# First attention of a ten-stage kernel: mask inside the position table, units ordered by head pairs, q on ScalarE, blank matmuls at the start, late waits first

**Profile.** The page is one execution under the profiler, slowest core; times in us unless marked ns, Lnnn a source line. Parts: engine busy times, 40 slices in busy tenths (PEclk is TensorE's granted clock), DMA queues, the critical chain, the costliest instruction groups (busy, mean ns, idle before and its releaser), DMA issues.

```text
span 427.7 us, 11848 instructions
## 1 busy us (share of the span) xinstructions
PE 289.1 (68%) x3268; PEld 221.9 (52%) x3273; DVE 261.3 (61%) x2309; ACT 211.4 (49%) x1169; POOL 21.1 (5%) x38
## 2 busy tenths in 40 slices
PE   3799889999856666665566666655666666556663
PEld 1466347643545555555555555555555555555552
DVE  2975554645356666666666666666666666666665
ACT  1687253263555454545455455555555555555552
POOL 7920000000000000000000000000000000000000
PEclk9999999889975555555555555555555555555555
DMA  7500000000000000000000000000000000000000
GB/s 301 214 3 2 0 0 2 0 2 0 0 3 2 0 0 0 0 0 0 0 0 0 0 0 0 0 0 0 0 0 0 0 0 0 0 0 0 0 0 12
DMA packets 2828, 5.78 MB, mean 14 GB/s; under 512 B 1408, under 2 KB 1792, under 8 KB 2816
## 3 DMA queue, kind: packets, MB, share of 16 engines
q1 hardware_dynamic: 2384, 4.55, 2.8%
q10 hardware_dynamic: 432, 1.08, 0.7%
HBM read 5.50 MB, written 0.13 MB: 13 GB/s over the span
## 4 chain that ended last, share of the span: by engine, by line
ACT 38%; PE 37%; DVE 13%; issue 8%; POOL 2%; DMA 1%; SPq 0%; ACTq 0%; DVEq 0%; POOLq 0%
PE bank L659 18%; ACT bank L380 17%; ACT go L374 11%; ACT gi L368 8%; DVE ha L933 6%; DVE terms_a L933 4%; PE bank L591 2%; POOL bias L233 2%; PE bank L439 2%; PE bank L419 2%; PE bank L428 2%; PE bank L391 2%; DMA bnd<-in_bands 1%; PE bank L603 1%; PE bank L552 1%
## 5 line engine op out<-in xcount | busy, mean ns | idle before, releaser
L659 PE MATMUL bank<-ha,vparts 128*128 128x1 f16 x1536 | 95.9, 169 | 118.0 <-DVE ha L933 118.0
L659 PEld LDWEIGHTS bank<-ha,vparts 128*128 128x128 f16 x1536 | 75.0, 107 | 140.9 <-DVE ha L933 140.9
L368 ACT ACTIVATE gi<-bank 128x1 f32<-128x1 f32 x256 | 43.8, 171 | 152.2 <-PE bank L659 152.2
L930 DVE TENSOR_SCALAR go<-go 128x1 f32<-128x1 f32 x256 | 39.4, 154 | 72.4 <-ACT go L374 72.4
L380 ACT ACTIVATE bank<-bank,hc,gi 128x2 f32<-128x2 f32 x256 | 83.5, 326 | 0.0
L659 PE MATMUL bank<-hb,vparts 128*128 128x1 f16 x768 | 69.5, 165 | 0.0
L933 DVE CUSTOM_DVE_ANT_0 terms_a<-bank,go 128x3 f32<-128x3 f32 x256 | 41.3, 161 | 29.5 <-ACT bank L380 0.2
L655 PE MATMUL bank<-x,w5s 128*128 (+1 forms) x198 | 55.7, 357 | 0.2 <-DVE x L769 0.2
L468 PE MATMUL bank<-ones,w5s 128*128 128x8 f32 x198 | 55.4, 354 | 0.0
L939 DVE SCALAR_TENSOR_TENSOR cell<-bank,gi,hc 128x1 f32<-128x1 f32 x256 | 54.7, 214 | 0.0
L659 PEld LDWEIGHTS bank<-hb,vparts 128*128 128x128 f16 x768 | 53.9, 104 | 0.0
(11 more groups left out here) (215 smaller groups left out, 301.1 us busy)
## 6 DMA issues: line engine op xcount, KB each, us to landing
w3s<-in_w SPq DMA_DIRECT2D x1, 804.0 KB, 10.5
ltr<-in_later SPq DMA_DIRECT2D x1, 709.0 KB, 7.7
bias<-in_positions ACTq DMA_DIRECT2D x1, 704.0 KB, 5.4
bias<-in_positions SPq DMA_DIRECT2D x1, 704.0 KB, 6.5
w2s<-in_w SPq DMA_DIRECT2D x1, 640.0 KB, 9.0
w5s<-in_w SPq DMA_DIRECT2D x1, 576.0 KB, 11.4
w0s<-in_w ACTq DMA_DIRECT2D x1, 336.0 KB, 4.0
w1s<-in_w SPq DMA_DIRECT2D x1, 256.0 KB, 7.9
```

The source lines that it names most:

```text
L368: act.activation(gi[:], bank[pre + 1][:, at:at + 1], ACT.Sigmoid, scale=1.0 / PRE)
L659: return mm(bank[3 * parity + k][:, at:at + 1], vparts[:, part, k], h, start=False, stop=False, skip_group_check=True)
L930: ts(go[:, two, 3:4], o, -1.0, None, ALU.mult).then_inc(on("minus_o"), 1)
```

**Old kernel.**

| what | value |
|---|---|
| device time, median of 3 (lowest to highest) | 431.09 us (429.8 to 431.19) |
| time of the profiled execution | 429.53 us |
| its span | 427.7 us |
| PE busy in the span | 289.1 us (68%) |
| DVE busy | 261.3 us (61%) |
| ACT busy | 211.4 us (49%) |
| POOL busy | 21.1 us (5%) |
| end of the last value matmul of the first attention | about 43.4 us |
| PE busy from 20.00 to 43.50 us | 23.22 us |

**Reference program.**

```python
qkv = x @ qkv_w + qkv_b
q, kk, v = jnp.split(qkv, 3, axis=-1)          # 8 heads of 8
q = q.reshape(B, H, W, NH, hd) * scale
attn = einsum(q, kn) + bias                    # kn, vn: the 7 x 7 neighbours of each position
a = softmax(attn over the 49 neighbours)
out = einsum(a, vn).reshape(B, H, W, C) @ proj_w + proj_b
gate = sigmoid(relu(x @ g1_w + g1_b) @ g2_w + g2_b)
y = layer_norm(x + out * gate)
```

**Change tried.** The mask is laid into the position table on the host (-1e30 outside the window), so the mask tensor (176 KB) and the 16 POOL operations go, and the sign of q changes. The table comes in four DMAs, one for each head pair, all on SP's queue. Units run pair by pair. q is made on ACT (two operations) instead of DVE, k is multiplied before q, the first two masked copies of k are made straight out of PSUM, the other six between the units. POOL sets the blank tile early and PE runs five blank matmuls before its first real work. One bias addition (`of[:, 0]`) moves into the unit loop. Where an instruction of PE has several waits, the one that ends last is now written first, in nine places of later stages.

```diff
-        UNITS = [(b, qt, pair) for qt in range(HALVES) for b in range(B) for pair in range(HEADS // 2)]
+        UNITS = [(b, qt, pair) for pair in range(HEADS // 2) for qt in range(HALVES) for b in range(B)]
+        PER_PAIR = HALVES * B
 ... SP
-            sp.dma_start(bnd[:], bands).then_inc(on("bands_in"), 16)
-            sp.dma_start(bias[:, 1], positions[:, 1]).then_inc(on("bias_in1"), 16)
+            for pair in range(HEADS // 2):
+                sp.dma_start(rel[:, pair], positions[:, pair]).then_inc(on("rel_in%d" % pair), 16)
 ... POOL
+            pool.memset(epsc[:, 0:1], 1e-5).then_inc(on("eps_set"), 1)
+            pool.memset(epsc[:, 1:2], 1e-3).then_inc(on("eps_set"), 1)
+            pool.memset(blank[:], 0.0).then_inc(on("blank_set"), 1)
             pool.memset(q0[:], 0.0).then_inc(on("q0_zero"), 1)
...
-            for qt in range(HALVES):
-                pool.wait_ge(on("bias_in%d" % qt), 16)
-                if qt == 0:
-                    pool.wait_ge(on("bands_in"), 16)
-                for h in range(HEADS):
-                    pool.tensor_tensor(bias[:, qt, h], c("band")[:, qt * KEYS:(qt + 1) * KEYS], bias[:, qt, h],
-                                       ALU.subtract).then_inc(on("bias_ready"), 1)
 ... ACT
-            act.dma_start(bias[:, 0], positions[:, 0]).then_inc(on("bias_in0"), 16)
+            act.wait_ge(on("eps_set"), 1)
+            ask_table(ACT.Tanh)
+            act.wait_ge(on("q0_mm"), 1)
+            act.wait_ge(on("q0_zero"), 1)
+            act.wait_ge(on("bq0s"), 1)
+            for b in range(B):
+                r = slice(b * C, (b + 1) * C)
+                act.activation(q0[r, b], bank[0][r, 0:N], ACT.Identity, scale=HD ** -0.5,
+                               bias=bq0s[r]).then_inc(on("q0"), 1)
 ... PE
+            pe.wait_ge(on("blank_set"), 1)
+            keep_clock(bank[1], WARM_UP)                  # WARM_UP = 5
+            pe.wait_ge(on("const_in"), 16)
             pe.wait_ge(on("x_in"), 16 * HALVES)
-            pe.wait_ge(on("const_in"), 16)
...
+            mm(bank[5][:, 0:N], cols(w0s, W0, "k"), xf[:], start=True, stop=True).then_inc(on("k0_mm"), 1)
             mm(bank[0][:, 0:N], cols(w0s, W0, "q"), xf[:], start=True, stop=True).then_inc(on("q0_mm"), 1)
-            mm(bank[1][:, 0:N], cols(w0s, W0, "k"), xf[:], start=True, stop=True).then_inc(on("k0_mm"), 1)
...
                 if u >= 4:
                     pe.wait_ge(on("neg_max"), 2 * (u - 3))
-                else:
+                if u % PER_PAIR == 0:
                     pe.wait_ge(on("km"), 2 * pair + 2)
...
+            pe.wait_ge(on("gst"), 1)
             pe.wait_ge(on("later_in"), 16)
-            pe.wait_ge(on("gst"), 1)
 ... (the same swap ahead of eight more matmuls of the later stages)
 ... DVE
+            ts(bq0s[:], v("bq0"), HD ** -0.5, None, ALU.mult).then_inc(on("bq0s"), 1)
...
-            dve.wait_ge(on("q0_mm"), 1)
-            dve.wait_ge(on("q0_zero"), 1)
-            for b in range(B):
-                r = slice(b * C, (b + 1) * C)
-                ts(q0[r, b], bank[0][r, 0:N], v("bq0")[r], -(HD ** -0.5), ALU.add, ALU.mult).then_inc(on("q0"), 1)
+            def masked_k(h):
+                head = c("heads")[:, h:h + 1]
+                if h < 2:
+                    m = ts(km[:, h], bank[5][:, 0:N], v("bk0"), head, ALU.add, ALU.mult)
+                else:
+                    m = ts(km[:, h], k0[:], head, None, ALU.mult)
+                m.then_inc(on("km"), 1)
             dve.wait_ge(on("k0_mm"), 1)
-            link(ts(k0[:], bank[1][:, 0:N], v("bk0"), None, ALU.add))
-            for h in range(HEADS):
-                ts(km[:, h], k0[:], c("heads")[:, h:h + 1], None, ALU.mult).then_inc(on("km"), 1)
+            for h in range(2):
+                masked_k(h)
+            ts(k0[:], bank[5][:, 0:N], v("bk0"), None, ALU.add).then_inc(on("k0"), 1)
...
-                                             bias[:, qt, 2 * pair + h], 1.0, 3.0e38, ALU.add, ALU.min,
+                                             rel[:, pair, qt, h], -1.0, 3.0e38, ALU.add, ALU.min,
...
+                if u % PER_PAIR < 2 and u // PER_PAIR < HEADS // 2 - 1:
+                    if u == 0:
+                        dve.wait_ge(on("k0"), 1)
+                    masked_k(2 * (u // PER_PAIR) + 2 + u % PER_PAIR)
```

More of the change, by code:

```diff
@@ L42 @@
 GATES = "gio"
+OUTSIDE = -1.0e30
+WARM_UP = 5
 CONST = dict(ident=P, centre=P, means=B, heads=HEADS)
-BANDS = dict(band=HALVES * KEYS)
 LATER = dict(group=P, eighths=B, dup0=P, diff=P, iota=E, onehot=E * P)
@@ L70, in cols, with build @@
     raise KeyError(name)
-def build(nc, x, const, bands, later, vec, positions, w0, w1, w2, w3, w4, w5, out):
+def build(nc, x, const, later, vec, positions, w0, w1, w2, w3, w4, w5, out):
     with ExitStack() as ctx:
@@ L89, in build @@
         xtm = sb("xtm", [P, HALVES, B, C])
-        cst, bnd, ltr = sb("cst", [P, width(CONST)]), sb("bnd", [P, width(BANDS)]), sb("ltr", [P, width(LATER)])
+        cst, ltr = sb("cst", [P, width(CONST)]), sb("ltr", [P, width(LATER)])
         vcs = sb("vcs", [P, width(VECS)])
@@ L93, in build @@
         w3s, w4s, w5s = sb("w3s", [P, width(W3)]), sb("w4s", [P, width(W4)]), sb("w5s", [P, width(W5)])
-        bias = sb("bias", [P, HALVES, HEADS, KEYS])
+        rel = sb("rel", [P, HEADS // 2, HALVES, 2, KEYS])
         def c(name):
-            for tile, columns in ((cst, CONST), (bnd, BANDS), (ltr, LATER)):
+            for tile, columns in ((cst, CONST), (ltr, LATER)):
                 if name in columns:
@@ L110, in build @@
         g1 = sb("g1", [32, N])
-        g2bh = sb("g2bh", [P, 1])
+        g2bh, bq0s = sb("g2bh", [P, 1]), sb("bq0s", [P, 1])
         gate = sb("gate", [P, N])
@@ L216, in _ @@
         def _(pool):
+            pool.memset(epsc[:, 0:1], 1e-5).then_inc(on("eps_set"), 1)
+            pool.memset(epsc[:, 1:2], 1e-3).then_inc(on("eps_set"), 1)
+            pool.memset(blank[:], 0.0).then_inc(on("blank_set"), 1)
             pool.memset(q0[:], 0.0).then_inc(on("q0_zero"), 1)
             pool.memset(vch[:], 0.0).then_inc(on("vch_zero"), 1)
-            pool.memset(blank[:], 0.0).then_inc(on("blank_set"), 1)
             pool.memset(kp[:], 0.0).then_inc(on("kpad_zero"), 1)
@@ L224, in _ @@
             pool.memset(ones[:], 1.0).then_inc(on("ones_set"), 1)
-            pool.memset(epsc[:, 0:1], 1e-5).then_inc(on("eps_set"), 1)
-            pool.memset(epsc[:, 1:2], 1e-3).then_inc(on("eps_set"), 1)
-            for qt in range(HALVES):
-                pool.wait_ge(on("bias_in%d" % qt), 16)
-                if qt == 0:
-                    pool.wait_ge(on("bands_in"), 16)
-                for h in range(HEADS):
-                    pool.tensor_tensor(bias[:, qt, h], c("band")[:, qt * KEYS:(qt + 1) * KEYS], bias[:, qt, h],
-                                       ALU.subtract).then_inc(on("bias_ready"), 1)
             pool.wait_ge(on("const_in"), 16)
@@ L268, in _ @@
             act.activation(g1[:], bank[3][0:32, 0:N], ACT.Relu, bias=v("g1b")[0:32]).then_inc(on("g1_ready"), 1)
+            act.wait_ge(on("v0_mm"), 4)
             act.wait_ge(on("vch_zero"), 1)
-            act.wait_ge(on("v0_mm"), 4)
             act.activation(vch[:, :, :, 0:HD].rearrange("p a h d -> p (a h) d"),
@@ L398, in _ @@
                   .then_inc(on("x_turned"), 1)
+            pe.wait_ge(on("xf"), 1)
             pe.wait_ge(on("w0_in"), 16)
-            pe.wait_ge(on("xf"), 1)
+            mm(bank[5][:, 0:N], cols(w0s, W0, "k"), xf[:], start=True, stop=True).then_inc(on("k0_mm"), 1)
             mm(bank[0][:, 0:N], cols(w0s, W0, "q"), xf[:], start=True, stop=True).then_inc(on("q0_mm"), 1)
-            mm(bank[1][:, 0:N], cols(w0s, W0, "k"), xf[:], start=True, stop=True).then_inc(on("k0_mm"), 1)
             mm(bank[3][0:32, 0:N], cols(w0s, W0, "g1"), xf[:], start=True, stop=True).then_inc(on("g1_mm"), 1)
@@ L425, in turn @@
                     pe.wait_ge(on("pt_ready"), u - 1)
+                if u == 1:
+                    pe.wait_ge(on("k0"), 1)
                 for h in range(2):
@@ L452, in _ @@
                     turn(u - 3)
-                if u == 5:
+                if u == 5 + NU // 2:
                     pe.wait_ge(on("gateh"), 1)
@@ L456, in _ @@
                     values(u - 5)
-            pe.wait_ge(on("blank_set"), 1)
             keep_clock(bank[4], 3)
@@ L497, in _ @@
             keep_clock(bank[1], 4)
+            pe.wait_ge(on("gst"), 1)
             pe.wait_ge(on("later_in"), 16)
-            pe.wait_ge(on("gst"), 1)
             mm(bank[2][:, 0:2], c("group"), gst[:], start=True, stop=True).then_inc(on("group_mm"), 1)
             keep_clock(bank[1], 7)
+            pe.wait_ge(on("xn"), 1)
             pe.wait_ge(on("w1_in"), 16)
-            pe.wait_ge(on("xn"), 1)
             mm(bank[0][:, 0:N], cols(w1s, W1, "q"), xn[:], start=True, stop=True).then_inc(on("q1_mm"), 1)
@@ L509, in _ @@
             m.then_inc(on("v1_mm"), 1)
+            pe.wait_ge(on("k1"), 1)
```

(41 more changed lines are left out.)

**Estimate beforehand.** PE was taken to bound the first attention from 20 to 43.5 us. Terms of 1.5 + 1.1 + 0.6 = 3.2, plus some 0.3, gave 431.1 - 3.5 = 427.6 us, range 425.2 to 429.8.

**After the run.** The kernel now needs 0.52% less time.

| | before | after |
|---|---|---|
| median (lowest to highest), 20 runs each | 430.41 us (428.78 to 432.82) | 428.26 us (427.78 to 429.15) |
| ratio of the runs, 95% interval | | 0.9948 (0.9936 to 0.996) |
| profiled execution, its span | 429.53, 427.7 us | 428.27, 426.5 us |
| POOL busy | 21.1 us | 12.2 us |
| constants there, first transpose | 5.99 us | 5.34 us |

The kernel is 2.15 us faster by the medians and 1.2 us by the two spans. The runs also lie much closer together: 1.4 us from lowest to highest instead of 4.0.

What follows compares the result with a forecast made beforehand.

Steps and rivals of the forecast that it cites:

- the swapped waits: Where two waits stand before a PE matmul: a tenth of a microsecond at about nine places, up to 0.9 us, 0.6 counted.
- the DMA traffic at the start: Ahead of the constants at the kernel's start: less DMA, some 0.3 us gained.
- The first term: Pipeline fill of the first attention: first row minimum 2 us earlier, 1.5 us of the 2.6 lost counted as won.
- The second term: PE's start: blank matmuls bring the higher rate to projections and first scores; only half counted, 1.1 us.
- The moved bias addition: One bias addition moved into the unit loop: brings nothing, since blank matmuls fill that time.
- The way to slower: Recurrence code placement or a clock dip in the expert stage: adds 2 to 5 us, near 432.5; chance of slower 0.04.

**Why the prediction was right or wrong.**

It forecast 427.6 us, 3.5 less than 431.1, and a faster kernel. Measured was 428.26 beside 430.41 us, 2.15 less, ratio 0.9948 (0.9936 to 0.996). The direction was right and the time lay in the range, but of the four terms only one, the swapped waits, had its size. Two were counted too large, and the smallest, the DMA traffic at the start, too small. That these errors partly cancelled is luck.

**The main cause of the faster time, as far as single pieces of the change show one, is where a DMA was issued.** The prediction gave "less DMA ahead of the constants" 0.3 us. Before, 704 KB of the position table went out on ACT's queue at the same 1.72 us at which SP's queue issued the 133 KB of constants that the first matmul needs. In the three profiles of kernels with that order the first transpose started at 5.99, 6.25 and 8.36 us; in the seven with the table behind the constants on SP's queue at 5.19 to 5.43. With half of the table back on ACT's queue it started at 5.75. With this one DMA moved in the kernel before, and nothing else, the time fell from 431.59 to 429.44 us, ratio 0.9953 (0.9933 to 0.9974). The other two pieces that were put alone into the kernel before gave less: the swapped waits 0.9982 (0.996 to 1.0005), POOL's merge taken out 1.0033 (1.0009 to 1.0058). With half of the table put back on ACT's queue in the changed kernel the ratio rose to 0.9974 (0.9949 to 0.9998), and the runs spread over 3.2 us instead of 1.4. In every batch the kernels with a part of the table on ACT's queue beside the constants spread over 3.2 to 5.2 us from lowest to highest, and those without over 0.9 to 2.8. The two profiles show 0.65 us; the medians show 2.15 for the move alone and about 1.1 for half of it undone. The intervals reach 0.2% to each side, so the exact share cannot be told from the swapped waits' beside it.

How the move shortens the typical execution is not shown. In its traced execution the first transpose came 0.60 us earlier, yet the attention ended 0.69 us later, since DVE's scaling of the first two units took 1.00 us longer beside POOL's shifted work. That the untraced slow runs had late constants is inferred from the one that was traced and from the spreads. That one had the first transpose at 8.36 us in an execution of 432.81 us, but its other loads were 1.3 us late as well. The Trainium skill's page "DMA: Bandwidth & Descriptors", section "Queues, rings and completion order", states that SP and ACT each own a queue on the same 16 DMA engines and that each engine takes turns between its queues packet by packet. By that rule a large transfer on the other queue takes a share of the engines from the constants, and the trace agrees: 4.1 us from issue to landing beside it, 3.6 without.

**The first term, a shorter fill of the pipeline (1.5 us counted), was right in mechanism and about twice too large.** The prediction said that the first row minimum would start 2 us earlier without six of the copies of k and without POOL beside them, and that 1.5 of it would last. It started 2.51 us earlier, 0.65 of that from the earlier constants. But from there to the first projection behind the units it took 31.22 us instead of 29.95, so 1.27 was given back, and 1.24 us in all, constants included, reached that projection. Of these, 0.48 lie ahead of the first scores and 0.76 behind them, which is the fill (32.02 us instead of 32.78). The missing step was ACT: it works in order, and the gate's tanh, which waits for a matmul behind two scores, stands before the first exponential. With the tanh moved behind the second unit's exponentials the stretch shrank to 30.29 us and the time to 426.96 us, ratio 0.9929 (0.9903 to 0.9955). With only POOL's merge taken out of the kernel before, the way from the first scores to the projection shrank by 0.87 us; the projection itself came no earlier, because the scores happened to begin 0.86 us later in that execution. And with all copies back ahead of the units in the changed kernel nothing was lost (0.9922).

**The second term failed: half of the gain from a faster start of PE (1.1 us counted).** The prediction reasoned that the blank matmuls end well before the constants arrive, and took half of 2.2 us as a hedge. It was nothing: the projections took 1.06 us each as before, and without the five blanks they did too (first scores at 10.73 us beside 10.95). The 1.8 us for three projections set 1.06 us, a duration with its tail, against 0.45, a piece of the chain without one; by starts the projections follow each other in 0.99 us before and in 0.54 with ten blanks, 1.35 us for three. With ten blanks, which leave no gap before the transposes, the same shape took 0.59 us with its tail, the scores began at 8.80 us, and the kernel took 426.83 us, ratio 0.9909 (0.9875 to 0.9942). So the whole gain of an early high rate was sized well (2.2 us said, 2.15 measured up to the first projection behind the units), but five blanks that end 1.67 us before the real work bring none of it. Whether the gap or the shorter busy time is the reason, no run separates.

**The third term, the swapped waits (0.6 us counted), was right.** The chain shows 0.04 us of issue where it had 0.14. With the swaps undone in the changed kernel the stages behind the attention took 0.23, 0.16 and 0.16 us longer, 0.55 in all, and with the swaps alone in the kernel before they were as short as in the changed one. By the ratios it is 1.3 us with the swaps undone (0.9978 instead of 0.9948) and 0.8 for the swaps alone (0.9982, 0.996 to 1.0005); both intervals hold 0.55. The change has ten such places in the later stages. The Trainium skill's page "Perfetto Trace Analysis", section "Identifying Dependency Chains", says that an instruction which waits on several engines may have separate semaphore instructions put before it. That would fit a wait of its own behind the one that ends last; which of the two is the separate one no trace here shows.

**The moved bias addition, judged to bring nothing, brought nothing**: 0.75 us from the last value matmul to the projection before, 0.76 after.

**The way to slower, a clock dip at a worse time or slower steps of the recurrence, did not come, but its ingredient was there.** The stretches at the lower clock differ from one profile to the next by more than most terms: the dilated attention took 15.98 us before, 18.03 after, and between 16.33 and 18.23 in the nine profiles of the experiments, with no relation to when it began. The expert stage had such a stretch, 1.1 us dear, in two of eleven profiles, both with the table on ACT's queue at the start; the third profile of that kind had none. This is why the spans of the two profiles differ by only 1.2 us. In the changed kernel the granted clock read 0.50 from 72 to 76 us with PE busy all of that time. What lets it fall there is open.

**What to carry to other kernels.**

Look at which transfers of another queue are under way beside the one that the first instruction waits for, and try the large one behind it; judge it by the spread of the runs as well as by one profile. Try blank matmuls at the start long enough to last until the first real work is there: here ten did and helped, five did not and brought nothing. When POOL's work is moved in time, look at which operation of DVE it now meets. When a wait is taken from one engine of a filling pipeline, look for the second chain of nearly the same length, above all for an operation that is not needed yet but stands ahead in an engine's order, before booking the gain.

**What the runs showed of the hardware.**

- The same DMA of 133 KB, issued at 1.72 us each time, took 3.4 to 3.6 us to land with no part of the table on the other queue, and 4.0, 4.1, 4.4 and 6.5 us with 704 KB issued there from the same moment on. In the execution with 6.5 the other loads were late too.
- PE's granted clock reads 1.00 from the first instruction, yet matmuls of 128x256 f32 took 1.06 us a pair until about 11 us and 0.59 later in the kernel. The granted clock in the rows does not show this start; the durations do. The moment at which the rate rose was not tied to the kernel: the eight value projections, begun between 9.4 and 10.0 us in seven profiles, took from 1.20 to 2.01 us, and 1.58 and 1.20 in two kernels that are alike up to there. Ten blanks that kept PE busy for 3.9 us until the transposes brought it forward, five (2.3 us) followed by a gap of 1.7 us did not.
- DVE's SBUF-to-SBUF multiplication of 128x256 f32 took 0.64 us beside POOL's additions and 0.34 without. The Trainium skill's page "VectorE: DVE Perf Modes", section "Mode 2×_2P", states that such an operation reads its one tensor through both of DVE's read ports, and the section on two Vector instructions with no wait between them that the second read interface is shared with GpSimd; the traces agree. A single longer operation of POOL holds DVE longer: one such multiplication took 1.16 us beside a cast on POOL of 1.03 us, and two scalings of 128x176 f32 took 1.32 us beside the same cast instead of 0.59.
- Of two waits ahead of a matmul of PE, the order alone was worth 0.10 us where the one that ends last was written second.
